# A factorized pair-interaction tower: units in an order of each chunk's own, more product buffers, embeddings for two chunks, weights by the unit

### What does this kernel compute?

```python
e = jnp.stack([tbl_0[ids[:, 0]], ..., tbl_31[ids[:, 31]]], axis=1)
p = inputs[:, ids_x, :]          # inputs is e; ids_x < ids_y are the fields of a pair
q = inputs[:, ids_y, :]
pw = jnp.einsum('bpi,pij->bpj', p, w)
z = jnp.einsum('bpj,bpj->bp', pw, q)
h = jnp.concatenate([z, dense_ctx], axis=1)
h = jnp.maximum(h @ W_top1 + b_top1, 0.0)
h = jnp.maximum(h @ W_top2 + b_top2, 0.0)
y = h @ W_top3
```

### Which lines change?

Each chunk has an order of its own of turned and summed units (TURN_AT), and other units are turned. There are 11 product buffers instead of 6, and the embeddings and their transposes are kept for two chunks (EC) instead of four; the gathers of chunk 2 and 3 wait until the products of the chunk that held the buffer are done. Weights are loaded by the unit, four at once, then two for each pair of embeddings that has landed, one pair later. Sums run at listed steps. In the last chunk z is transposed at step 30 instead of behind the loop, and GpSimd sums 9 units instead of 11. Layers of the earlier chunks run some steps later.

```diff
...
-TURNED = [2, 3, 4, 6, 9, 10, 11, 12, 15, 16, 19, 20, 21, 23, 24, 28]
+TURNED = [2, 3, 4, 6, 8, 9, 10, 12, 13, 16, 18, 22, 23, 25, 26, 30]
 SUMMED = [u for u in range(NU) if u not in TURNED]
...
-BY_VECTOR = [{0: 3, 4: 10, 5: 10, 7: 14, 10: 19, 12: 25, 13: 29}, {2: 6, 4: 9, 6: 12, 7: 17, 10: 19, 12: 22}, {1: 6, 4: 9, 5: 11, 8: 16, 10: 20, 12: 23, 14: 27}, {0: 4}]
-BY_POOL = (2, 3, 4, 6, 7, 8, 9, 10, 11, 12, 15)
+TURN_AT = [TURNED, [1, 3, 4, 6, 8, 11, 12, 13, 14, 16, 19, 20, 21, 24, 26, 27], [2, 4, 5, 8, 9, 10, 12, 13, 15, 16, 17, 20, 21, 24, 26, 28], [1, 2, 5, 6, 7, 9, 11, 12, 13, 16, 17, 19, 21, 22, 26, 27]]
+ORDER = []
+for _c in range(BCH):
+    _b, _a = iter(TURNED), iter(SUMMED)
+    ORDER += [next(_b) if _i in TURN_AT[_c] else next(_a) for _i in range(NU)]
+STEP = {(_t // NU, _u): _t for _t, _u in enumerate(ORDER)}
+BY_VECTOR = [{1: 5, 2: 8, 4: 8, 7: 15, 10: 21, 11: 23, 13: 26}, {3: 7, 4: 13, 6: 15, 7: 15, 8: 18, 11: 21, 13: 27}, {2: 8, 5: 11, 6: 12, 8: 17, 12: 25, 13: 25}, {5: 12, 15: 28}]
+BY_POOL = [(), (), (), (0, 1, 3, 7, 8, 10, 11, 12, 13)]
+POOL_LATE = 2
...
-    return a // NA * NU + SUMMED[a % NA]
+    return STEP[a // NA, SUMMED[a % NA]]
...
 def step_b(b):
-    return b // NT * NU + TURNED[b % NT]
+    return STEP[b // NT, TURNED[b % NT]]
...
 def row_summer(b):
-    if b // NT == BCH - 1 and b % NT in BY_POOL:
+    if b % NT in BY_POOL[b // NT]:
         return "pool"
...
 UR = 3
-PR = 6
+PR = 11
 RB = 6
-SB = 4
-WCH = 16
-WU = NU // WCH
-W_EARLY = 3
-ROWS_LATE = 4
+EC = 2
+W_AT_ONCE = 4
+W_LAG = 1
+ROWS_LATE = 5
 MULTS = {"four": 1, "a": 3, "b": 2}
...
-    return sum(MULTS[UNITS[v % NU][0]] for v in range(t + 1))
+    return sum(MULTS[UNITS[u][0]] for u in ORDER[:t + 1])
...
-XN = [1, 4, 4, 4]
+    return min(STEP[c, u] for u in range(NU) if any(k in slot_of(u, b, s)[:2] for b in range(2) for s in range(4)))
...
+XN = [1, 2, 4, 4]
 GROUPS = [(0, k, 1) for k in range(KP)] + [(c, k, XN[c]) for c in range(1, BCH) for k in range(0, KP, XN[c])]
...
-AHEAD = [4, 3, 9, 9]
-MLP_AT = {'z': 4, 'l1a': 7, 'l1b': 12, 'l2': 17, 'l3': 24}
-USERS = [(max(-1, first(c, k) - AHEAD[c]), "x", g) for g, (c, k, _) in enumerate(GROUPS)]
-USERS += [((c + 1) * NU + at, what, c) for c in range(BCH) for what, at in MLP_AT.items()
-          if c < BCH - 1 or what != "l1b"]
-USERS.sort(key=lambda v: (min(v[0], NS), v[1] != "x", v[0], v[2]))
+AHEAD = [3, 3, 6, 12]
+MLP_AT = {'z': 8, 'l1a': 14, 'l1b': 16, 'l2': 19, 'l3': 24}
+Z_LAST = 30
+USERS = [(max(-1, min(first(c, k + i) for i in range(n)) - AHEAD[c]), "x", g) for g, (c, k, n) in enumerate(GROUPS)]
+USERS += [((c + 1) * NU + at, what, c) for c in range(BCH - 1) for what, at in MLP_AT.items()]
+USERS += [((BCH - 1) * NU + Z_LAST, "z", BCH - 1)] + [(NS, what, BCH - 1) for what in ("l1a", "l2", "l3")]
+USERS.sort(key=lambda v: (v[0], v[1] != "x", v[2]))
 TURNS = {t: [v[1:] for v in USERS if v[0] == t] for t in range(-1, NS)}
...
-SUMS_LATE = 3
-SUMS = {min(NS, step_a(SB * i + SB - 1) + SUMS_LATE): i for i in range(BCH * NA // SB)}
+SUMS_AT = [(1, 8, 9, 12, 17, 18, 20, 21, 22, 26, 27, 28), (1, 7, 12, 24, 30), (5, 10, 25, 31), (2, 7, 12, 13, 21, 28)]
+SUMS_LATE = 2
+def z_part(a):
+    return a // NA + (a >= BCH * NA - ZU)
+SUMS, _a = {}, 0
+for _t in range(NS):
+    if _t % NU in SUMS_AT[_t // NU]:
+        SUMS[_t] = [a for a in range(_a, BCH * NA) if step_a(a) <= _t - SUMS_LATE and z_part(a) == z_part(_a)]
+        _a += len(SUMS[_t])
+SUMS[NS] = list(range(_a, BCH * NA))
+Z_OUT = [1 + min(t for t in SUMS if (c + 1) * NA - 1 in SUMS[t]) for c in range(BCH - 1)]
+Z_EARLY = 1 + min(t for t in SUMS if BCH * NA - ZU - 1 in SUMS[t])
...
         identity = sb("identity", [P, P])
-        emb = sb("emb", [P, BCH, FIELDS, EMB])
-        eT = sb("eT", [P, KP, BATCH])
+        emb = sb("emb", [P, EC, FIELDS, EMB])
+        eT = sb("eT", [P, KP, EC * P])
         ws = sb("ws", [P, NU, 4, P])
...
+        def ecols(c):
+            return slice(c % EC * P, (c % EC + 1) * P)
...
             sp.dma_start(identity[:], ident).then_inc(s_ident, 16)
-            for i in range(WCH):
-                if i >= W_EARLY:
-                    sp.wait_ge(s_emb[i - W_EARLY], 16 * 2)
-                sp.dma_start(ws[:, WU * i:WU * (i + 1), :, :], w[:, WU * i:WU * (i + 1), :, :]).then_inc(s_w[i], 16)
+            for u in range(NU):
+                if u >= W_AT_ONCE:
+                    sp.wait_ge(s_emb[(u - W_AT_ONCE) // 2 + W_LAG], 16 * 2)
+                sp.dma_start(ws[:, u, :, :], w[:, u, :, :]).then_inc(s_w[u], 16)
+            sp.wait_ge(s_emb[KP - 1], 16 * 2)
...
         def _(pool):
+            def row_sums(b):
+                pool.wait_ge(mult_done, mults(step_b(b)))
+                if b >= 2 * NT:
+                    pool.wait_ge(zt_ready, b // NT - 1)
+                halves = rows_done(b - 1, "pool") * 5
+                t = turned[:, b % RB, :, :]
+                for i in range(5):
+                    n = EMB >> i + 1
+                    if i:
+                        pool.wait_ge(halved, halves + i)
+                    nc.gpsimd.tensor_tensor(t[:, :, 0:n], t[:, :, 0:n], t[:, :, n:2 * n], ALU.add).then_inc(halved, 1)
+                pool.wait_ge(halved, halves + 5)
+                z = zB[:, b // NT % 2, b % NT * 16:b % NT * 16 + 16]
+                nc.gpsimd.tensor_tensor(z, t[:, :, 0], t[:, :, 1], ALU.add).then_inc(rows_pool, 1)
...
                         pool.wait_ge(u_ready, (c - 1) * NU + x + 1)
+                    if c >= EC and x == 0:
+                        pool.wait_ge(mult_done, mults((c - EC + 1) * NU - 1))
                     nc.gpsimd.indirect_dma_start(
-                        out=emb[:, c, x, :], out_offset=None, in_=tables[x],
+                        out=emb[:, c % EC, x, :], out_offset=None, in_=tables[x],
                         in_offset=bass.IndirectOffsetOnAxis(ap=idx[:, c, x:x + 1].bitcast(U32), axis=0),
                     ).then_inc(s_emb[c * KP + x // 2], 16)
+                    for b in range((c - 1) * NT, c * NT):
+                        if c and row_summer(b) == "pool" and min(step_b(b) % NU + POOL_LATE, FIELDS - 1) == x:
+                            row_sums(b)
             for b in range(last * NT, BCH * NT):
                 if row_summer(b) == "pool":
-                    pool.wait_ge(mult_done, mults(step_b(b)))
-                    pool.wait_ge(zt_ready, last - 1)
-                    halves = rows_done(b - 1, "pool") * 5
-                    t = turned[:, b % RB, :, :]
-                    for i in range(5):
-                        n = EMB >> i + 1
-                        if i:
-                            pool.wait_ge(halved, halves + i)
-                        nc.gpsimd.tensor_tensor(t[:, :, 0:n], t[:, :, 0:n], t[:, :, n:2 * n], ALU.add).then_inc(halved, 1)
-                    pool.wait_ge(halved, halves + 5)
-                    z = zB[:, last % 2, b % NT * 16:b % NT * 16 + 16]
-                    nc.gpsimd.tensor_tensor(z, t[:, :, 0], t[:, :, 1], ALU.add).then_inc(rows_pool, 1)
+                    row_sums(b)
...
                 act.wait_ge(xt_ready, g + 1)
-                nc.scalar.copy(eT[:, k:k + n, cols(c)], pt[:, 0:n, :]).then_inc(pt_read, 1)
+                if c >= EC:
+                    act.wait_ge(mult_done, mults((c - EC + 1) * NU - 1))
+                nc.scalar.copy(eT[:, k:k + n, ecols(c)], pt[:, 0:n, :]).then_inc(pt_read, 1)
...
                 for b in range(BCH * NT):
-                    if step_b(b) == t - ROWS_LATE and row_summer(b) == "act":
+                    if t == min(step_b(b) + ROWS_LATE, NS - NU + Z_LAST - 1) and row_summer(b) == "act":
                         row_sums(b)
-            copy_z(last)
             layer1(last, 0)
...
                 for b in range(BCH * NT):
-                    if row_summer(b) == "dve" and t == b // NT * NU + BY_VECTOR[b // NT][b % NT]:
+                    if row_summer(b) == "dve" and t == max(step_b(b), b // NT * NU + BY_VECTOR[b // NT][b % NT]):
                         row_sums(b)
-                if t > NU and t % NU == 3:
-                    z_rows(t // NU - 1, 0, ZA)
+                if t in Z_OUT:
+                    z_rows(Z_OUT.index(t), 0, ZA)
                 if t == Z_EARLY:
...
             def products(t):
-                c, u = divmod(t, NU)
-                if c == 0 and u % WU == 0:
-                    pe.wait_ge(s_w[u // WU], 16)
+                c, u = t // NU, ORDER[t]
+                if c == 0:
+                    pe.wait_ge(s_w[u], 16)
                 pe.wait_ge(pt_read, PLACE["x", GROUP_OF[c, UNITS[u][1]]] + 1)
...
                     through_pt(*user)
-                if t in SUMS:
-                    sums_of(SUMS[t])
-            transpose_z(last)
+                for a in SUMS.get(t, ()):
+                    sums(a)
             pe.wait_ge(z_out, BCH)
...
```

More of the change, by code:

```diff
@@ L98 @@
 UR = 3
-PR = 6
+PR = 11
 RB = 6
-SB = 4
-WCH = 16
-WU = NU // WCH
-W_EARLY = 3
-ROWS_LATE = 4
+EC = 2
+W_AT_ONCE = 4
+W_LAG = 1
+ROWS_LATE = 5
```

(45 more changed lines are left out.)

### Where does the old version spend its time?

How to read it: one execution, slowest core, us unless ns; L and a number is a source line. 1 busy time by engine, 2 the same in 40 slices (tenths; PEclk the granted TensorE clock), 3 DMA queues, 4 the chain that set the end, 5 groups by cost and what they waited for, 6 DMA issues and landing times.

```text
span 229.8 us, 7188 instructions
## 1 busy us (share of the span) xinstructions
PE 201.0 (87%) x2584; PEld 143.6 (63%) x2584; DVE 177.0 (77%) x208; ACT 142.4 (62%) x1082; POOL 156.5 (68%) x198
## 2 busy tenths in 40 slices
PE   0114899889989999999999999999999999999495
PEld 0003546556668577775895857767877677677383
DVE  0000689999999899999988989999989949798301
ACT  2000029999776399878999898967770825058002
POOL 4777777777777777777777765657614989898400
PEclk9999999999999999999999999999999999999889
DMA  5777877861111111111111110111100000000000
GB/s 167 223 228 231 272 229 217 298 210 33 23 31 28 28 31 24 33 29 27 30 28 29 28 31 17 24 22 28 26 14 4 3 0 3 0 6 4 0 0 3
DMA packets 7590, 15.29 MB, mean 67 GB/s; under 512 B 2817, under 2 KB 3073, under 8 KB 7426
## 3 DMA queue, kind: packets, MB, share of 16 engines
q1 hardware_dynamic: 3458, 10.62, 14.0%
q0 software_dynamic: 4096, 4.20, 8.7%
HBM read 14.82 MB, written 0.00 MB: 64 GB/s over the span
## 4 chain that ended last, share of the span: by engine, by line
PE 65%; POOL 17%; issue 7%; DVE 6%; DMA 3%; ACT 1%; DVEq 0%; POOLq 0%
PE pu L468 20%; PE pu L460 20%; PE pz L485 11%; POOL turned L265 11%; POOL emb L250 5%; PE pt L492 5%; PE pt L435 4%; DVE turned L362 4%; DVE prod L376 2%; PE pt L504 2%; DMA emb<-in_tbl,idx 2%; PE pu L492 2%; DMA idx<-in_ids 1%; PE pt L514 1%; PE pt L446 1%
## 5 line engine op out<-in xcount | busy, mean ns | idle before, releaser
L250 POOL DMA_INDIRECT emb<-in_tbl,idx x128 | 121.0, 945 | 46.3 <-issue 30.2
L284 ACT ACTIVATE turned<-turned 128x64 f32<-128x64 f32 x512 | 122.5, 244 | 0.1
L284 ACT ACTIVATION_READ_ACCUMULATOR turned<-turned 128x1 f32 x512 | 97.3, 190 | 0.0
L376 DVE TENSOR_TENSOR prod<-pu,eT 128x512 f32<-128x512 f32 (+2 forms) x96 | 74.1, 816 | 30.0 <-PE pu L468 29.9
L362 DVE TENSOR_TENSOR turned<-pu,emb 128x1024 f32<-128x1024 f32 x64 | 76.5, 1217 | 7.3 <-PE pu L460 7.3
L468 PEld LDWEIGHTS pu<-eT,ws 64*128 64x128 f32 x1024 | 63.7, 192 | 17.6 <-issue 15.6
L468 PE MATMUL pu<-eT,ws 64*128 64x128 f32 x1024 | 71.1, 284 | 3.0 <-DVE turned L362 1.3
L460 PE MATMUL pu<-ws,eT 64*128 64x512 f32 x256 | 66.9, 621 | 0.1
L265 POOL TENSOR_TENSOR turned<-turned 128x512 f32<-128x512 f32 (+4 forms) x55 | 33.3, 606 | 11.3 <-DVE turned L362 7.9
L275 ACT COPY eT<-pt 128x128 f32<-128x128 f32 (+1 forms) x28 | 11.0, 394 | 39.1 <-PE pt L435 39.1
L485 PEld LDWEIGHTS pz<-prod,select 128*32 128x32 f32 x1024 | 27.0, 110 | 8.4 <-DVE prod L376 6.1
(11 more groups left out here) (24 smaller groups left out, 39.5 us busy)
## 6 DMA issues: line engine op xcount, KB each, us to landing
ws<-in_w SPq DMA_DIRECT2D x16, 512.0 KB, 4.0
emb<-in_tbl,idx POOLq DMA_INDIRECT x128, 2.4
w1s<-in_w SPq DMA_DIRECT2D x1, 1024.0 KB
zT<-in_dense SPq DMA_DIRECT2D x1, 512.0 KB, 7.3
w2s<-in_w SPq DMA_DIRECT2D x1, 512.0 KB
idx<-in_ids SPq DMA_DIRECT2D x1, 64.0 KB, 1.9
identity<-in_ident SPq DMA_DIRECT2D x1, 64.0 KB, 1.9
w3s<-in_w SPq DMA_DIRECT2D x1, 1.0 KB
```

The lines of the kernel that those rows point to most:

```text
L250: nc.gpsimd.indirect_dma_start(out=emb[:, c, x, :], out_offset=None, in_=tables[x], in_offset=bass.IndirectOffsetOnAxis(ap=idx[:, c, x:x + ...
L284: i = nc.scalar.activation(t, t, ACT.Copy, accum_out=zB[:, b // NT % 2, b % NT * 16 + v:b % NT * 16 + v + 1])
L376: nc.vector.tensor_tensor(p[:, banks, slots, :], u[:, banks, slots, :], e, ALU.mult).then_inc(mult_done, 1)
```

### How long did it take before?

| | |
|---|---|
| time, median of three | 231.44 us |
| profiled execution: its time, its span | 231.69 us, 229.8 us |
| busy: TensorE, VectorE, ScalarE, GpSimd | 201.0, 177.0, 142.4, 156.5 us |
| chain that ended last, by engine | TensorE 65%, GpSimd 17%, VectorE 6% |
| 40 to 60 us: TensorE, VectorE busy | 18.35, 19.97 of 20 us |
| a row sum on ScalarE, 122.5 us / 32 | 3.8 us |
| row sums on GpSimd, start to start at 178.92 and 182.54 us | 3.62 us |
| a gather, from issue to landing (median) | 2.4 us |
| the two transposes of the last z, at 215.41 us | 0.41 us |
| issue of x=9, x=11, x=13 (the last fields of k=4, 5, 6) ends | 15.25, 17.75, 20.25 us |

### What did the forecast say?

TensorE was taken to bound the kernel from about 64 to 185 us, with VectorE full in chunk 0. Start, chunk 0, end and breaks: 231.4 - 2.5 - 1 - 2.5 + 1.2 = 226.6 us, between 222.5 and 231.0.

### Faster or slower?

Faster: a run takes 3.4% less time than it did.

The changed kernel took 223.24 us (median of four runs, 223.01 to 224.78), the kernel before 231.56 beside it. The ratio on record is 0.9664, 95% interval 0.963 to 0.9699; the two medians alone give 0.964. The profiled execution took 223.29 us, with a span of 221.5.

What follows compares the result with a forecast made beforehand.

Steps and rivals of the forecast that it cites:

- The two ends: Kernel's start and end, where, with chunk 0, time could go: 2.5 us counted at each end.
- The end: Before layer 1: 2.7 us wait for GpSimd's last sum plus z's turn and copy; 2.5 of 3.6 us counted.
- The turn of z inside the loop: Last chunk: z turned before the last product, taking 0.41 + 0.51 us from ahead of layer 1.
- The forecast wait of the turn on ScalarE or VectorE: End: z's turn can wait for ScalarE's last row sum (3.8 us) or VectorE's, so 2.5 of 3.6 us counted.
- The start: First products: first needs only k=4, second only k=5, at least 1 us; with earlier gathers 2.5 us in all.
- The weights: Start: 1 MB instead of 1.5 MB at once, later ones further behind, should land gathers sooner; within the 2.5 us.
- Eleven buffers and small batches: Chunk 0, where VectorE is full: eleven product buffers and small batches of sums may save another 1 us.
- breaks: TensorE, mostly chunk 0: each turned unit behind a sum costs 0.2 us more; 3.2 at most, 1.2 us counted.

### Why was the prediction right, and which terms were off?

The forecast, 226.6 us within 222.5 to 231.0, held: 223.24 us, 8.3 less than before where the sum had 4.8. The two ends were named rightly as the places, and hold 8.0 of the 8.3 us; both were sized too small, and the cost set against them hardly came. The main cause is that TensorE no longer waits for GpSimd's last row sum and no longer runs at half the clock behind that wait: 4.1 of the 8.3 us.

1. **The end, forecast 2.5 us, measured 4.1 to 4.7.** This is the larger part of the gain, and its cause is GpSimd: with only its load cut from eleven row sums to nine in the kernel before, the time fell from 231.37 to 227.29 us. In the profiles, what passes behind VectorE's last multiplication fell from 15.5 to 10.8 us with the whole change. Before, TensorE waited 2.69 us for GpSimd's last sum. The prediction added this wait and the turn (transposition) of z behind it to 3.6 us, took 1.1 off for new waits, and put what the wait does to the clock at nothing. That last step failed. Of the 4.7 us, 3.1 are layer 1 beginning earlier, seen from VectorE's last multiplication; the other 1.6 are the clock. Behind the wait TensorE ran at a granted clock of 0.50 (1.2 GHz) for some 3.4 us, and 18 matmuls of layer 1 took 3.69 us instead of 2.17; with the wait gone the clock is 1.00 to the end. The Trainium skill, "TensorE: Matmul & The Clock Gate", Part 1 on the clock gate, says that the array falls to 1.2 GHz when TensorE has been idle and goes back to 2.4 when it is busy. The trace agrees, with 0.50 behind the 2.69 us of idling and 1.00 where that is gone.

2. **The turn of z inside the loop, counted as part of those 2.5 us (0.41 + 0.51 hidden).** With z turned behind the loop again the changed kernel's profiled span was 221.6 against 221.5 us, with 10.8 us behind VectorE's last multiplication in both; layer 1 began at 209.76 instead of 209.64, released by VectorE both times. The step overlooked that layer 1 waits for VectorE's multiplications of the last step but one anyway. The forecast wait of the turn on ScalarE or VectorE did not come either. The 0.9 us did leave the path, but with GpSimd's wait: with nine sums alone and the turn still behind the loop, layer 1 begins 0.9 us ahead of the end of VectorE's last multiplication, nearly as in the changed kernel (1.0); before the change it began 2.0 us behind it.

3. **The start, forecast 2.5 us, measured 3.3 to 3.6.** The prediction let the first product need one transposition less, and the second no longer stand behind that of the pair k=6. This mechanism was right: the second product starts at 21.84 instead of 24.06 us, and the first eight steps end 3.3 us earlier. With the transposes four steps ahead again in chunk 0 alone, the changed kernel took 226.81 us, 3.6 more; 2.9 us of that profile's loss lie in the first eight steps. What was left out is the clock again: TensorE's instructions are long early on (16 of a product 2.08 us, later 1.06), up to the first entry of the granted clock, 1.00, which stands at 24.21 us after the change and at 29.21 before. In all four profiles in which TensorE stops for k=6 it stands at 28.1 to 29.6 us, in the four without the stop at 23.3 to 26.6.

4. **The weights, counted within the start.** Loading them by the unit did bring the first product forward, by 0.74 us. With the old loads put back the changed kernel took 223.77 us (223.29 to 225.62), and its profile had the same span of 221.5 us, but there the clock's first entry happened to stand 0.9 us earlier. No gain of this part is shown beyond the noise; the prediction gave it a share that no run bears out.

5. **Eleven buffers and small batches, forecast 1 us in chunk 0; breaks (a turned unit behind a sum takes 0.2 us more), forecast to cost 1.2 us.** Behind the first eight steps chunk 0 took 34.8 us before and 34.3 after, chunks 1 to 3 together 142.6 and 142.7. In that stretch of chunk 0 VectorE idled for 0.3 us before and not at all after (30 to 60 us: 9.97 to 10.00 us of every 10 in both), so buffers had little left to shorten, and breaks of TensorE hide there. At most 0.5 us of the first term is there, and 0.1 of the second is seen. What the new orders, buffers and batches do one by one was not tried.

6. **What is not settled.** The nine sums and three steps ahead for the first eight transposes, both put into the kernel before, gave 225.23 us (223.85 to 226.15), 2.0 more than the changed kernel. The trace puts 1.6 of this within the first eight steps, where the clock's first entry stands at 26.59 us instead of 24.21; why, no run shows. With three steps ahead for all of chunk 0 in the old order it was 226.23 us (225.16 to 228.19). In its profile ScalarE's copies of transposed embeddings came up to 5.5 us behind the transposition, and TensorE waited 1.84 and 1.52 us. In the changed kernel none of chunk 0 came more than 0.61 us behind, and there the start is kept. Which of its other settings does that (ScalarE's sums a step later, other sums on VectorE, another order) was not taken apart.

### What carries over to other kernels?

A wait of TensorE right ahead of dense work can cost more than its length, as here 1.5 us behind a wait of 2.7: look up the granted clock of the work behind it, and add what that work takes at the lower level. Where the clock's list has no entry yet, as in the start of a kernel, go by the lengths of equal instructions. Look for the engine with the last dependent result (here GpSimd, 3.6 us a sum) before shortening anything else; taking two pieces from it was worth half of a change of many parts. Work that waits on a producer should not be queued ahead of work that is ready, but what is moved closer to its use must still be copied in time by an engine that may be in a long operation.

### What did the runs show of the hardware?

TensorE's early instructions had about twice their later length (64x512 products in fours 1.92 us, later 1.03 to 1.13). In the eight traces the lengths change where the list of granted clocks has its first entry, 1.00; ahead of it there is none, and the profile's column reads 1.00 all the same. When this came varied between runs of nearly the same start: with the first product at 20.17 us at 23.30, with the first at 20.25 at 26.59 us. In the four runs without a stop ahead of k=6 it came at 23.30, 24.21, 24.93 and 26.59 us, in the four with one (0.60 to 1.79 us) at 28.14, 28.45, 29.21 and 29.57. The Trainium skill, "TensorE: Matmul & The Clock Gate", Part 1, also says that the point of the change depends on the run. The two starts above, of different kernels, agree.
